# LSTM with residual on 8 cores: fp16 differences in the fine steps, and the general path placed first in the programs

## The chip, the cores and the metric

The kernel runs on one Trainium2 chip, as the same program on its 8 cores, each with 4 of the 32 batch rows. Times are device microseconds of the slowest core. A profiled execution gives one trace; the times read from it are those of the slowest core, core 0.

## The reference, cut to what matters

```
xW = einsum('ntd,dg->ntg', x, Wx) + b          # x: (32, 256, 256), Wx: (256, 1024)
def step((h, c), xw_t):
    a = xw_t + h @ Wh                          # Wh: (256, 1024)
    i, f, o = sigmoid(a[:, 0:256]), sigmoid(a[:, 256:512]), sigmoid(a[:, 512:768])
    g = tanh(a[:, 768:])
    c = f * c + i * g
    h = o * tanh(c)
    return (h, c), h
h starts as the condition (32, 256), c as 0; 256 steps; y = x + all h
```

Everything is float32. Step t needs the h and c of step t-1, so in the reference 256 steps follow one another.

## The kernel before, in words

The 256 steps of time are cut into 16 segments of 16 places, and all segments run at once: with 4 rows a core that makes 64 columns, and hidden units lie on the partitions, in two blocks of 128. A step of the kernel moves every segment by one place. A segment needs the end state of the segment before it, so there are several sweeps over the 16 places: each sweep starts from the end states of the sweep before, shifted by one segment (4 columns; `h_hi`, `h_lo` and `c` have 4 more columns in front, and a step that opens a sweep reads from column 0 instead of 4). `PLAN` (line 59) has four sweeps: sweep 0 does places 8 to 15, sweeps 1 to 3 do all, 56 steps in all, t = 0 to 55. Steps 0 to 19 are coarse: one product of `wh_hi` with `h_hi`, both fp16. Steps 20 to 55 are fine: h and Wh are each split into an fp16 high part and an fp16 rest, and there are three products, hi by hi, lo by hi, hi by lo.

After the last sweep DVE compares the end states of the last two sweeps (lines 799 to 816), PE counts the partitions that agree (line 615), and every engine reads the verdict from SBUF (`if_disagree`, line 286). If a partition disagrees, a general path of 16 further fine sweeps, 256 steps, is run; its instructions lie inside the `If`, between the test and the end of each engine's program.

A step goes round the engines like this. The x part of the gates has been computed ahead into SBUF (`xw_coarse`, or `xw_hi` and `xw_lo` in float32r). PE puts it into three PSUM banks with an identity matrix as weights (`inject`, line 524; IFG0 and IFG1 hold gates i, f and g of the hidden blocks 0 and 1, with 192 columns each, O holds both o gates with 128). A bank can be filled again only when ACT has read it, so `inject` of step t+1 waits, bank by bank, for `tanh_g` of block 0, of block 1, and for `sig_o` of step t (line 534). Then PE adds the products of Wh with h (`gates`, line 540, 128x128 weights by 64 columns; 8 such make up the gates for one block k of h and one pair of parts), 16 matmuls in a coarse step and 48 in a fine one. In a fine step 27 of them stand ahead of the signal that bank IFG0 is complete (`run`, lines 555 to 589), in a coarse step 9. In steps 2 to 20 PE also works off products of x and Wx for later steps (`project`) between the recurrence and `inject`.

ACT turns the banks into `sig_if` and `tanh_g` of each block and `sig_o` (lines 433 to 438). DVE makes f*c (`forget`), i*g (`enter`) and their sum (`next_c`) for each block, in the order forget 0, enter 0, forget 1, then in coarse steps enter 1, sum 0, sum 1 and in fine steps sum 0, enter 1, sum 1. ACT makes `tanh_c` (line 442). DVE writes `h_hi` = fp16(sig_o * tanh_c * 2^14) for both blocks (line 720), which releases PE; in fine steps it also writes the full h of block 1 (line 724) and both `h_lo` (line 729), while POOL computes the full h of block 0 (line 356) and, in the last sweep, y (line 360). SP stores y in six pieces and issues all loads at the start.

All order is written out by hand, with semaphores. Ahead of step 0, PE runs 28 matmuls on a tile of ones (`keep_warm`, line 592), then 16 first products; DVE meanwhile finds the largest weight, from which the scale of Wh comes, through two small matmuls (lines 601 and 604), and `keep_warm(8)` (line 606) covers the time until the scaled weights are ready.

Of the kernel before, what the change touches and what calls it, by code (L numbers as in the profile page):

```python
# [27 lines left out]
P = 128  # L28
# [18 lines left out]
WARM_UP = 28  # L47
# [7 lines left out]
TOLERANCE = 2.0 ** -19  # L55

# [5 lines left out]

class Step:


    def __init__(self, t, sweep, place, coarse, opens, last):
        self.t, self.sweep, self.place = t, sweep, place
        self.coarse = coarse
        self.opens = opens
        self.fine = not coarse  # L70
        self.last = last


def steps_of(plan, t0, sweep0):
    flat = [(n, place) for n, (first, _) in enumerate(plan) for place in range(first, SEG_LEN)]
    steps = [Step(t0 + at, sweep0 + n, place, place < plan[n][1], place == plan[n][0] and sweep0 + n > 0, n == len(plan) - 1)
             for at, (n, place) in enumerate(flat)]
    for step, after in zip(steps, steps[1:]):
        step.fine = step.fine or not after.coarse
    return steps  # L80


MAIN = steps_of(PLAN, 0, 0)
REST = steps_of(GENERAL, len(MAIN), len(PLAN))
FIRST_FINE = next(s.t for s in MAIN if s.fine)
# [4 lines left out]
LAST_SWEEP = len(PLAN) - 1  # L90
# [44 lines left out]
def lstm_residual(nc, x, h0, Wx, Wh, bias, eye, out):  # L135
    ctx = ExitStack()
    with ctx:
# [44 lines left out]
        h_lo = sb("h_lo", [P, BLOCKS, ROWS + COLS], F16)  # L182
        c = sb("c", [P, BLOCKS, ROWS + COLS])
# [9 lines left out]
        agrees = sb("agrees", [P, 2, BLOCKS, COLS - ROWS])  # L193
# [43 lines left out]
        s_hi = [sem(f"h_hi{m}_ready") for m in range(BLOCKS)]  # L237
# [4 lines left out]
        s_stored = sem("y_stored")  # L242
        s_check = sem("comparison_steps")
# [6 lines left out]
        def own(tile, m):  # L250

            return tile[:, m, ROWS:ROWS + COLS]

# [32 lines left out]
        def if_disagree(engine):  # L286
# [7 lines left out]
        def _(sp):  # L294
            sp.dma_start(wx_raw[:, 0], Wx[:, 0]).then_inc(s_wx[0], 16)
# [10 lines left out]
            def store_all(y_before, stores_before):  # L306
                start = 0
                for end in STORE_ENDS:
                    sp.wait_ge(s_y, y_before + end)
                    sp.dma_start(out[:, start:end], y_sb[:, start:end]).then_inc(s_stored, 16)  # L310
                    start = end
                sp.wait_ge(s_stored, 16 * (stores_before + N_STORES))

            store_all(0, 0)
            with if_disagree(sp):
                store_all(SEG_LEN, N_STORES)
# [4 lines left out]
        def _(pool):  # L321
            nc.gpsimd.memset(h_hi[:].bitcast(I32), 0).then_inc(s_zero, 1)
            nc.gpsimd.memset(h_lo[:].bitcast(I32), 0).then_inc(s_zero, 1)
            nc.gpsimd.memset(c[:], 0.0).then_inc(s_zero, 1)

# [23 lines left out]
            def run(steps):  # L349

                for s in steps:
                    number = s.t - FIRST_FINE + 1
                    h_of = h_f32[s.sweep % 2][:, s.place]
                    if s.fine:
                        pool.wait_ge(s_tanh_c[0], s.t + 1)
                        nc.gpsimd.tensor_tensor(h_of[:, 0], sig_o[:, 0], tanh_c[:, 0], ALU.mult).then_inc(s_h[0], 1)  # L356
                    if s.last:
                        pool.wait_ge(s_h[0], number)
                        pool.wait_ge(s_h[1], number)
                        nc.gpsimd.tensor_tensor(y_sb[:, s.place], h_of, x_sb[:, s.place], ALU.add).then_inc(s_y, 1)  # L360

# [7 lines left out]
            with if_disagree(pool):  # L369
                pool.wait_ge(s_stored, 16 * N_STORES)  # L370
                run(REST)
# [4 lines left out]
        def _(act):  # L376
# [22 lines left out]

            act.wait_ge(s_x[1], 16)  # L400
# [24 lines left out]
            unscale = act.alloc_register("unscale")  # L425
            act.reg_load(unscale, un_scale[0:1, 0:1].bitcast(I32))

            def run(steps):
                for s in steps:
                    t = s.t  # L430
                    for m in range(BLOCKS):
                        act.wait_ge(s_ifg[m], t)
                        nc.scalar.activation(sig_if[:, m].rearrange("p f c -> p (f c)"), gate_psum(m)[:, 0:2 * COLS],  # L433
                                             ACT.Sigmoid, scale=unscale).then_inc(s_sig_if[m], 1)
                        nc.scalar.activation(tanh_g[:, m], gate_psum(m)[:, 2 * COLS:3 * COLS], ACT.Tanh,  # L435
                                             scale=unscale).then_inc(s_tanh_g[m], 1)
                    act.wait_ge(s_o, t)
                    nc.scalar.activation(sig_o[:].rearrange("p m c -> p (m c)"), gate_psum(BLOCKS)[:, 0:2 * COLS],  # L438
                                         ACT.Sigmoid, scale=unscale).then_inc(s_sig_o, 1)
                    for m in range(BLOCKS):  # L440
                        act.wait_ge(s_c[m], t + 1)
                        nc.scalar.activation(tanh_c[:, m], own(c, m), ACT.Tanh).then_inc(s_tanh_c[m], 1)  # L442
                    if t == 1:
                        cut_coarse(6, REST_OF_HALF)
                        cut_coarse(5, REST_OF_HALF)
                    if t == 2:
                        cut_coarse(3, REST_OF_HALF)
                        nc.scalar.activation(eye_scaled[:, :], eye_sb[:, :], ACT.Copy, scale=full_scale[:, 0:1]).then_inc(s_eye, 1)
                    for tile in tiles_done(t, full=False):
                        if (tile, WHOLE) in COPIES["act"]:  # L450
                            cut_coarse(tile, WHOLE)
                    for tile in tiles_done(t, full=True):
                        cut_tile(tile)

            run(MAIN[1:])
            with if_disagree(act):
                run(REST)
# [4 lines left out]
        def _(pe):  # L462
# [60 lines left out]

            def inject(s):
# [4 lines left out]
                if s.t in FULL_FROM:  # L529
                    pe.wait_ge(s_eye, 1)  # L530
                    full_copied(pe, FULL_FROM[s.t])
                for bank, regions in enumerate((*R_IFG, R_O)):

                    pe.wait_ge(s_sig_o if regions is R_O else s_tanh_g[bank], s.t)
                    for n, (eye_part, part) in enumerate(parts):
                        nc.tensor.matmul(gate_psum(bank)[:, 0:len(regions) * COLS], eye_part[:, :],  # L536
                                         part[:, s.place, regions[0]:regions[-1] + 1].rearrange("p r c -> p (r c)"),
                                         start=(n == 0), stop=False, skip_group_check=True)

            def gates(s, bank, k, weights, state):  # L540

                start = 0 if s.opens else ROWS
                for at, r in enumerate((*R_IFG, R_O)[bank]):
                    done = nc.tensor.matmul(gate_psum(bank)[:, at * COLS:(at + 1) * COLS], weights[:, k, r], state[:, k, start:start + COLS],  # L544
                                            start=False, stop=False, skip_group_check=True)
                return done

            def high(s, bank, k):
                done = gates(s, bank, k, wh_hi, h_hi)
                return done if s.coarse else gates(s, bank, k, wh_lo, h_hi)  # L550
# [4 lines left out]
            def run(steps):  # L555
                IFG0, IFG1, O = range(GATE_BANKS)
                for at, s in enumerate(steps):
# [5 lines left out]
                    done = high(s, IFG0, 1)  # L563
                    if not s.coarse:
                        gates(s, IFG1, 1, wh_hi, h_hi)
                        pe.wait_ge(s_lo[0], t - FIRST_FINE)
                        low(s, IFG0, 0)
                        pe.wait_ge(s_lo[1], t - FIRST_FINE)
                        done = low(s, IFG0, 1)
                    done.then_inc(s_ifg[0], 1)  # L570
                    if s.coarse:
                        done = high(s, IFG1, 1)
                    else:
                        gates(s, IFG1, 1, wh_lo, h_hi)
                        low(s, IFG1, 0)
                        done = low(s, IFG1, 1)
                    done.then_inc(s_ifg[1], 1)
                    for k in range(BLOCKS):
                        done = high(s, O, k)
                        if not s.coarse:  # L580
                            done = low(s, O, k)
                    done.then_inc(s_o, 1)
                    if t == 1:
                        pe.wait_ge(s_tanh_g[0], t + 1)
                        keep_warm(BRIDGE[0])
                    for tile, kind, k in products_of(t):
                        project(tile, kind, k)
# [3 lines left out]
            pe.wait_ge(s_ones, 1)  # L591
            keep_warm(WARM_UP)
# [16 lines left out]
            pe.wait_ge(s_zero, 3)  # L609
# [4 lines left out]
            pe.wait_ge(s_check, 7)  # L614
            nc.tensor.matmul(psum[0:1, 0, 0:2], all_agree[:, :], ones[:, 0:2], start=True, stop=True,
                             skip_group_check=True).then_inc(s_count, 1)
            with if_disagree(pe):
                inject(REST[0])
# [250 lines left out]
```

## Time and profile before

| | |
|---|---|
| median of 3 runs | 176.52 us (175.92 to 176.93) |
| profiled execution | 178.69 us, of which the span of core 0 is 176.3 us |
| spans of the other cores | 171.6 to 173.9 us |
| granted TensorE clock, mean of core 0 | 0.971 |
| busy | PE 153.0 us, PEld 127.1, DVE 121.7, ACT 95.4, POOL 28.9 |
| loads | HBM read 3.22 MB, written 1.05 MB |

The span is the time from the first to the last instruction; 2.39 us of the profiled execution lie around it. PE is the matmul side of TensorE and PEld its weight loads. A matmul's duration holds its way through the array, so that matmuls that follow each other overlap: what one costs in a stream is the distance between starts. A chain of waits goes back from the last instruction over what released what. Names ending in q are the engines' sequencers, where branches, register loads and semaphore instructions run.

### The profile page before, as it was taken

What the parts mean: (1) busy time and instruction counts of PE and PEld (TensorE: products, weight loads), DVE (VectorE), ACT (ScalarE), POOL (GpSimd) and SP (SyncE); (2) the same over time, 40 slices, a digit from 0 to 9 for tenths busy, and PEclk for the clock granted to TensorE, in tenths of its full rate; (3) what the DMA queues carried; (4) which work ended last, traced back from release to release, by engine and by line L of the source; (5) the groups of instructions that cost most, each with busy time, mean ns of one, the idle gap of its engine ahead of it and who ended that gap; (6) DMA issues with size and microseconds to landing.
All of it is one profiled execution on the core that took longest, in us unless ns stands there. A gap on an engine that the chain in (4) does not pass through costs nothing.

```text
span 176.3 us, 6628 instructions; the slowest of 8 cores (171.6 to 176.3 us)
## 1 busy us (share of the span) xinstructions
PE 153.0 (87%) x2573; PEld 127.1 (72%) x2574; DVE 121.7 (69%) x617; ACT 95.4 (54%) x428; POOL 28.9 (16%) x70
## 2 busy tenths in 40 slices
PE   6957499899999999998999999999999999999900
PEld 2425256577777777997898898988888988989800
DVE  1159949998998787788667667667666676676670
ACT  3027438787777776564644645545546445455420
POOL 1235310000000000101111111011132232322310
PEclk9999659999999999999999999999999999999995
DMA  4996000000000000000000000000000101001110
GB/s 70 230 198 225 8 4 4 0 4 0 4 0 6 0 0 6 4 0 6 4 0 4 4 2 4 4 2 4 6 0 4 63 6 59 6 4 59 33 30 11
DMA packets 2483, 4.73 MB, mean 27 GB/s; under 512 B 528, under 2 KB 1040, under 8 KB 2448
## 3 DMA queue, kind: packets, MB, share of 16 engines
q1 hardware_dynamic: 2448, 4.27, 9.3%
q8 instruction: 21, 0.34, 0.9%
q14 instruction: 14, 0.11, 0.3%
HBM read 3.22 MB, written 1.05 MB: 24 GB/s over the span
## 4 chain that ended last, share of the span: by engine, by line
PE 44%; DVE 35%; ACT 7%; DMA 6%; issue 4%; SPq 0%; DVEq 0%
PE psum L544 24%; PE psum L473 14%; DVE prod L747 8%; DVE c L753 8%; DVE prod L742 7%; DMA wx_raw<-Wx 6%; ACT sig_if L433 6%; DVE h_hi L720 4%; PE psum L536 3%; DVE x_lo L637 3%; PE psum L466 2%; DVE w_max_of L668 1%; ACT tanh_c L442 1%; PE psum L497 1%; DVE xw_coarse L632 1%
## 5 line engine op out<-in xcount | busy, mean ns | idle before, releaser
L544 PE MATMUL psum<-h_hi,wh_hi 128*128 128x64 f16 x880 | 56.6, 194 | 6.9 <-DVE h_hi L720 6.8
L433 ACT ACTIVATE sig_if<-psum 128x128 f32<-128x128 f32 x110 | 30.8, 281 | 44.2 <-PE psum L544 43.9
L544 PEld LDWEIGHTS psum<-h_hi,wh_hi 128*128 128x128 f16 x880 | 41.5, 98 | 12.4 <-DVE h_hi L720 12.2
L544 PE MATMUL psum<-h_hi,wh_lo 128*128 128x64 f16 x576 | 46.3, 192 | 0.0
L742 DVE TENSOR_TENSOR prod<-sig_if,c 128x64 f32<-128x64 f32 x110 | 24.7, 225 | 27.6 <-ACT sig_if L433 27.6
L544 PE MATMUL psum<-h_lo,wh_hi 128*128 128x64 f16 x576 | 36.4, 194 | 0.3 <-DVE h_lo L729 0.2
L442 ACT ACTIVATE tanh_c<-c 128x64 f32<-128x64 f32 x110 | 26.1, 254 | 15.8 <-DVE c L753 7.5
L356 POOL TENSOR_TENSOR h_f<-sig_o,tanh_c 128x64 f32<-128x64 f32 x37 | 13.3, 361 | 117.6 <-ACT tanh_c L442 117.6
L544 PEld LDWEIGHTS psum<-h_hi,wh_lo 128*128 128x128 f16 x576 | 31.5, 97 | 0.0
L536 PE MATMUL psum<-xw_hi,eye_scaled 128*128 128x192 f32 (+1 forms) x108 | 29.8, 310 | 0.0
L720 DVE SCALAR_TENSOR_TENSOR h_hi<-sig_o,tanh_c 128x64 f16<-128x64 f32 x108 | 23.0, 227 | 9.5 <-ACT tanh_c L442 9.5
L544 PEld LDWEIGHTS psum<-h_lo,wh_hi 128*128 128x128 f16 x576 | 27.8, 97 | 0.5 <-DVE h_lo L729 0.5
L536 PE MATMUL psum<-xw_lo,eye_scaled 128*128 128x192 f32 (+1 forms) x108 | 26.5, 274 | 0.0
L435 ACT ACTIVATE tanh_g<-psum 128x64 f32<-128x64 f32 x110 | 25.4, 231 | 0.0
L747 DVE TENSOR_TENSOR prod<-sig_if,tanh_g 128x64 f32<-128x64 f32 x110 | 24.1, 219 | 0.0
L753 DVE TENSOR_TENSOR c<-prod 128x64 f32<-128x64 f32 x110 | 22.7, 221 | 1.4
L473 PE MATMUL psum<-x_hi,wx_hi 128*128 128x512 f32 x64 | 20.7, 421 | 2.6 <-DVE wx_hi L662 1.3
L536 PEld LDWEIGHTS psum<-xw_lo,eye_scaled 128*128 128x128 f32 x108 | 20.5, 190 | 0.0
L536 PEld LDWEIGHTS psum<-xw_hi,eye_scaled 128*128 128x128 f32 x108 | 20.3, 188 | 0.1
L438 ACT ACTIVATE sig_o<-psum 128x128 f32<-128x128 f32 x55 | 15.9, 289 | 0.0
L466 PE MATMUL psum<-ones 128*128 128x512 bf16 x41 | 13.4, 492 | 1.9 <-DVE ones L625 1.4
L473 PEld LDWEIGHTS psum<-x_hi,wx_hi 128*128 128x128 f32 x64 | 10.6, 188 | 4.5 <-DVE wx_hi L662 1.7
(80 smaller groups left out, 162.1 us busy)
## 6 DMA issues: line engine op xcount, KB each, us to landing
wx_raw<-Wx SPq DMA_DIRECT2D x2, 512.0 KB, 8.6
x_sb<-x SPq DMA_DIRECT2D x2, 512.0 KB, 8.6
wh_raw<-Wh SPq DMA_DIRECT2D x4, 256.0 KB, 10.2
y<-y_sb SPq DMA_DIRECT2D x3, 256.0 KB, 2.5
y<-y_sb SPq DMA_DIRECT2D x1, 128.0 KB, 2.5
y<-y_sb SPq DMA_DIRECT2D x2, 64.0 KB, 1.7
eye_sb<-eye SPq DMA_DIRECT2D x1, 64.0 KB, 9.5
bias_sb<-bias SPq DMA_DIRECT2D x1, 4.0 KB, 10.6
```

Source lines behind the costliest of these rows:

```text
L433: nc.scalar.activation(sig_if[:, m].rearrange("p f c -> p (f c)"), gate_psum(m)[:, 0:2 * COLS], ACT.Sigmoid, scale=unscale).then_inc(s_sig ...
L435: nc.scalar.activation(tanh_g[:, m], gate_psum(m)[:, 2 * COLS:3 * COLS], ACT.Tanh, scale=unscale).then_inc(s_tanh_g[m], 1)
L438: nc.scalar.activation(sig_o[:].rearrange("p m c -> p (m c)"), gate_psum(BLOCKS)[:, 0:2 * COLS], ACT.Sigmoid, scale=unscale).then_inc(s_si ...
L442: nc.scalar.activation(tanh_c[:, m], own(c, m), ACT.Tanh).then_inc(s_tanh_c[m], 1)
L466: nc.tensor.matmul(psum[:, 0], ones[:, 0:P], ones[:, :], start=True, stop=True, skip_group_check=True)
L473: return nc.tensor.matmul(to, weights[:, k, r], inputs[:, k, places(half)], start=start, stop=False, skip_group_check=True)
L536: nc.tensor.matmul(gate_psum(bank)[:, 0:len(regions) * COLS], eye_part[:, :], part[:, s.place, regions[0]:regions[-1] + 1].rearrange("p r ...
L544: done = nc.tensor.matmul(gate_psum(bank)[:, at * COLS:(at + 1) * COLS], weights[:, k, r], state[:, k, start:start + COLS], start=False, s ...
L720: nc.vector.scalar_tensor_tensor(own(h_hi, m), sig_o[:, m], H_SCALE, tanh_c[:, m], ALU.mult, ALU.mult).then_inc(s_hi[m], 1)
L742: nc.vector.tensor_tensor(prod[:, m, F], sig_if[:, m, F], c[:, m, state], ALU.mult).then_inc(s_prod[m], 1)
L747: nc.vector.tensor_tensor(prod[:, m, I], sig_if[:, m, I], tanh_g[:, m], ALU.mult).then_inc(s_prod[m], 1)
L753: nc.vector.tensor_tensor(own(c, m), prod[:, m, I], prod[:, m, F], ALU.add).then_inc(s_c[m], 1)
```

## The change

Three things are changed.

1. **Fine steps.** fp16(h) is kept for each place in `h_hat`, written in the sweeps as they go. Steps 0 to 19 write it from DVE (`fresh_h`) and use it as they used `h_hi`. Step 20 has two products, `wh_hi` and `wh_lo` with the fp16 h of step 19. Steps 21 to 55 compute `delta` = fp16(2^14 h - h_hat), with the `h_hat` that an earlier sweep left for the same place (zero in the columns that none has written). PE enters the 32 products of `h_hat` with `wh_hi` and `wh_lo` directly behind each bank's `inject`, a step ahead, and the step itself has 16 products of `delta` with `wh_hi`, 9 of them before IFG0 is complete. The full h of both blocks and both `delta` are on DVE; POOL makes y only. ACT writes `h_hat` anew from the full h, one step late (`renew`). DVE takes the largest delta of each 4 places in the last sweep (`largest_delta`), and that it is below a limit is one more condition of the verdict. All steps use the order enter 1, sum 0, sum 1.
2. **General path.** Its instructions are placed first in each engine's program. Each engine jumps over them at its start, PE after 8 of the 28 warm-up matmuls, DVE after its two first memsets, ACT after its first table load, POOL and SP at once. Behind the verdict stands a compare and branch to the general path, or to the end, which lies directly behind.
3. **POOL** clears two more tiles at the start, of 1088 words a partition each.

```
+DELTA_CHUNK = 4
-WARM_UP = 28
+WARM_ENTRY = 8
+WARM_UP = 20
...
+        def general_path(engine, name):
+            opened[name] = nc.cur_bb
+            engine.br("main_" + name)
+            with nc.body("general_" + name, valid_engines=[engine.engine]):
+                yield
+                engine.br("agreed_" + name)
+            nc.switch_bb("main_" + name)
+
+        def leave_if_agreed(engine, name):
             engine.wait_ge(s_verdict, 1)
-            agreeing = engine.value_load(verdict[0:1, 0:1], min_val=0, max_val=P)
-            return engine.If(agreeing < P)
+            agreeing = engine.alloc_register("agreeing")
+            engine.reg_load(agreeing, verdict[0:1, 0:1])
+            engine.br_lt(agreeing, P, on_true="general_" + name, on_false="agreed_" + name)
+            nc.switch_bb("agreed_" + name, parent=opened[name])
...
+            def renew(s):
+                for m in range(BLOCKS):
+                    act.wait_ge(s_h[m], s.h_count)
+                nc.scalar.activation(h_hat[:, s.place, :, ROWS:ROWS + COLS], h_f32[s.sweep % 2][:, s.place], ACT.Copy,
+                                     scale=H_SCALE).then_inc(s_hat, 1)
...
             def inject(s):
...
+                if s.kind == DELTA_STEP and MAIN[s.t - 1].hat_needed:
+                    pe.wait_ge(s_hat, MAIN[s.t - 1].hat_needed)
                 for bank, regions in enumerate((*R_IFG, R_O)):
                     pe.wait_ge(s_sig_o if regions is R_O else s_tanh_g[bank], s.t)
...
+                    if s.kind == DELTA_STEP:
+                        for k in range(BLOCKS):
+                            for weights in (wh_hi, wh_lo):
+                                gates(s, bank, k, weights, h_hat[:, (s.place - 1) % SEG_LEN])
...
+            def recur(s, bank, k):
+                if s.kind == DELTA_STEP:
+                    return gates(s, bank, k, wh_hi, delta[:, (s.place - 1) % SEG_LEN])
+                done = gates(s, bank, k, wh_hi, h_hat[:, (s.place - 1) % SEG_LEN])
+                return done if s.coarse else gates(s, bank, k, wh_lo, h_hat[:, (s.place - 1) % SEG_LEN])
...
+                    pe.wait_ge(s_hi[0], t)
+                    recur(s, IFG0, 0)
+                    recur(s, IFG1, 0)
+                    pe.wait_ge(s_hi[1], t)
+                    recur(s, IFG0, 1).then_inc(s_ifg[0], 1)
+                    recur(s, IFG1, 1).then_inc(s_ifg[1], 1)
+                    recur(s, O, 0)
+                    recur(s, O, 1).then_inc(s_o, 1)
...
+            def delta_h(s, m):
+                dve.wait_ge(s_h[m], s.h_count)
+                nc.vector.scalar_tensor_tensor(own(delta[:, s.place], m), h_f32[s.sweep % 2][:, s.place, m], H_SCALE,
+                                               own(h_hat[:, s.place], m), ALU.mult, ALU.subtract).then_inc(s_hi[m], 1)
...
+                    else:
+                        full_h(s, 0)
+                        full_h(s, 1)
+                        if s.hat_needed:
+                            dve.wait_ge(s_hat, s.hat_needed)
+                        delta_h(s, 0)
+                        delta_h(s, 1)
```

## Rows read from the trace of the kernel before

**Rows 1.** The page: shares of the chain that ended last.

```profile
PE 44%; DVE 35%; ACT 7%; DMA 6%; issue 4%; SPq 0%; DVEq 0%
```

**Rows 2.** The chain of waits in order of time: start us, us, what.

```profile
71.66 1.42 PE psum L544 x48
73.07 0.78 PE psum L473 x3
73.85 0.24 PE psum L497 x10
...
75.67 0.29 ACT sig_if L433
...
140.26 0.29 ACT sig_if L433
...
167.01 0.29 ACT sig_if L433
```

**Rows 3.** Timeline, a fine step: start us, us, engine line op out<-in xcount [idle before].

```profile
139.55 0.35 DVE L729 SCALAR_TENSOR_TENSOR h_lo<-h_f,h_hi 128x64 f16<-128x64 f32 x2
...
140.43 0.22 ACT L435 ACTIVATE tanh_g<-psum 128x64 f32<-128x64 f32 x1
...
140.70 0.35 PE L536 MATMUL psum<-xw_hi,eye_scaled 128*128 128x192 f32 x1
...
140.90 0.27 PE L536 MATMUL psum<-xw_lo,eye_scaled 128*128 128x192 f32 x1
```

**Rows 4.** Timeline, two coarse steps, the second with PE full.

```profile
26.88 0.28 ACT L433 ACTIVATE sig_if<-psum 128x128 f32<-128x128 f32 x1
...
28.30 0.37 DVE L720 SCALAR_TENSOR_TENSOR h_hi<-sig_o,tanh_c 128x64 f16<-128x64 f32 x2 [0.19 <-ACT tanh_c L442]
...
50.50 0.63 PE L544 MATMUL psum<-h_hi,wh_hi 128*128 128x64 f16 x16
...
50.97 0.28 ACT L433 ACTIVATE sig_if<-psum 128x128 f32<-128x128 f32 x1 [0.23 <-PE psum L544]
```

**Rows 5.** Timeline of PE alone, inject between products of fp16 weights.

```profile
73.96 0.34 PE L536 MATMUL psum<-xw_hi,eye_scaled 128*128 128x192 f32 x1
74.13 0.27 PE L536 MATMUL psum<-xw_lo,eye_scaled 128*128 128x192 f32 x1
...
74.55 0.28 PE L536 MATMUL psum<-xw_lo,eye_scaled 128*128 128x128 f32 x1
74.66 0.27 PE L544 MATMUL psum<-h_hi,wh_hi 128*128 128x64 f16 x3
```

**Rows 6.** Lines L289, L290, L137: sequencer instructions, ns min/median/max, first and last start.

```profile
L289 SPq TENSOR_LOAD <-verdict x1: 462/462/462, 171.6 to 171.6; - x1
...
L290 PEldq COMPARE_BRANCH  x1: 3905/3905/3905, 172.0 to 172.0; - x1
...
L137 SPq DRAIN  x1: 7/7/7, 172.6 to 172.6; - x1
...
L137 DVEq DRAIN  x1: 57/57/57, 175.9 to 175.9; - x1
```

**Rows 7.** Timeline of the front, up to the first products of step 1.

```profile
1.45 8.20 PE L466 MATMUL psum<-ones 128*128 128x512 bf16 x28 [1.45 <-DVE ones L625]
...
19.42 0.27 PE L601 MATMUL psum<-eye_sb,row_pow 128*1 128x128 bf16 x1 [2.73 <-DVE row_pow L693]
...
20.57 3.19 PE L466 MATMUL psum<-ones 128*128 128x512 bf16 x7 [0.33 <-issue]
...
22.43 0.34 DVE L680 SCALAR_TENSOR_TENSOR h_hi<-sig_o,tanh_c 128x64 f16<-128x64 f32 x2
...
23.99 0.26 PE L544 MATMUL psum<-h_hi,wh_hi 128*128 128x64 f16 x1
```

**Rows 8.** Busy time by stretch: PE, PEld, DVE, ACT, POOL, PEclk, DMA share, GB/s.

```profile
8.00:10.00 2.00, 1.65 (x8) 0.56 (x6) 1.10 (x1) 0.63 (x1) 2.00 (x1) 1.00 1.01 270
```

**Rows 9.** Groups of instructions by line: count | busy, mean ns | idle before.

```profile
L668 DVE TENSOR_REDUCE w_max_of<-wh_raw 128x1 f32<-128x512 f32 x4 | 2.5, 670 | 0.0
```

More of the change, by code:

```diff
@@ L69, in __init__ @@
         self.opens = opens
-        self.fine = not coarse
         self.last = last
-def steps_of(plan, t0, sweep0):
-    flat = [(n, place) for n, (first, _) in enumerate(plan) for place in range(first, SEG_LEN)]
-    steps = [Step(t0 + at, sweep0 + n, place, place < plan[n][1], place == plan[n][0] and sweep0 + n > 0, n == len(plan) - 1)
-             for at, (n, place) in enumerate(flat)]
+        self.fresh = False
+        self.h_count = 0
+        self.hat_count = 0
+        self.hat_needed = 0
@@ new lines, in steps_of @@
+def steps_of(plan, t0, sweep0, general):
+    flat = [(n, place) for n, (first, _) in enumerate(plan) for place in range(first, SEG_LEN)]
+    steps = []
+    for at, (n, place) in enumerate(flat):
+        kind = GENERAL_STEP if general else COARSE_STEP if place < plan[n][1] else DELTA_STEP
+        if kind == DELTA_STEP and steps[-1].coarse:
+            kind = DIRECT_STEP
+        steps.append(Step(t0 + at, sweep0 + n, place, kind, place == plan[n][0] and sweep0 + n > 0, n == len(plan) - 1))
@@ L78, in steps_of @@
     for step, after in zip(steps, steps[1:]):
-        step.fine = step.fine or not after.coarse
+        step.fresh = after.kind in (COARSE_STEP, DIRECT_STEP)
     return steps
-MAIN = steps_of(PLAN, 0, 0)
-REST = steps_of(GENERAL, len(MAIN), len(PLAN))
-FIRST_FINE = next(s.t for s in MAIN if s.fine)
+MAIN = steps_of(PLAN, 0, 0, False)
+REST = steps_of(GENERAL, len(MAIN), len(PLAN), True)
+LAST_SWEEP = len(PLAN) - 1
+EXACT = [s for s in MAIN + REST if not s.fresh]
+for number, s in enumerate(EXACT):
+    s.h_count = number + 1
@@ L304, in _ @@
             sp.dma_start(x_sb[:, places(0)], x[:, places(0)]).then_inc(s_x[0], 16)
[L306 to L312, printed above, removed]
             store_all(0, 0)
-            with if_disagree(sp):
-                store_all(SEG_LEN, N_STORES)
+            leave_if_agreed(sp, "sp")
             sp.nop()
@@ L424, in _ @@
             act.wait_ge(s_scale, 6)
-            unscale = act.alloc_register("unscale")
             act.reg_load(unscale, un_scale[0:1, 0:1].bitcast(I32))
[L428 to L453, printed above, removed]
             run(MAIN[1:])
-            with if_disagree(act):
-                run(REST)
+            leave_if_agreed(act, "act")
             act.nop()
@@ L522, in project @@
                     done.then_inc(s_tile if full else s_coarse_tile, 1)
+            IFG0, IFG1, O = range(GATE_BANKS)
             def inject(s):
@@ L548, in high, with run_general @@
             def high(s, bank, k):
-                done = gates(s, bank, k, wh_hi, h_hi)
-                return done if s.coarse else gates(s, bank, k, wh_lo, h_hi)
+                gates(s, bank, k, wh_hi, h_hi)
+                return gates(s, bank, k, wh_lo, h_hi)
             def low(s, bank, k):
                 return gates(s, bank, k, wh_hi, h_lo)
-            def run(steps):
-                IFG0, IFG1, O = range(GATE_BANKS)
+            def run_general(steps):
                 for at, s in enumerate(steps):
@@ L591, in _ @@
             pe.wait_ge(s_ones, 1)
+            keep_warm(WARM_ENTRY)
+            with general_path(pe, "pe"):
+                inject(REST[0])
+                run_general(REST)
             keep_warm(WARM_UP)
@@ L657, in _ @@
+            end = MAIN[-1]
+            with general_path(dve, "dve"):
+                dve.wait_ge(s_y, SEG_LEN)
+                for m in range(BLOCKS):
+                    high_h(end, m)
+                    low_h(end, m)
+                run(REST)
             dve.wait_ge(s_wx[0], 16)
```

328 lines of the change are left out of this document (193 added, 135 removed).

## The prediction, as made before the changed kernel ran

> **What bounds the kernel now.** First the page's chain shares [rows 1]: 44% PE, 35% DVE, 7% ACT. That is a ring through three engines, not one full engine. Then the chain in order of time [rows 2]: from the first `sig_if` of step 21 (75.67) to that of step 55 (167.01) are 34 steps in 91.34 us, 2.69 each, so the fine steps are half of the span. Then the timeline of one of them [rows 3] for what stands in the ring: after `h_lo` PE finishes bank IFG0, ACT starts `sig_if` at 140.26, `tanh_g` of block 0 starts at 140.43 and lasts 0.22, and at 140.70, 0.44 after `sig_if` began, PE may enter the next step's x part. In the kernel before PE then has only six matmuls and waits for h; the ring is 27 matmuls, ACT, DVE, ACT, DVE. Last the sequencer's rows at the end [rows 6]: PE's compare and branch takes 3.9 us, from 172.0 to 175.9, and the span ends at 176.3 with nothing computed after 171.2.
>
> **The change, part by part.**
>
> *Ring through DVE, fine steps.* A coarse step has already the new order and the new 9 matmuls ahead of IFG0. With PE full, its first matmul is at 50.50 and `sig_if` at 50.97: 0.47 [rows 4]. From `sig_if` at 26.88 to the start of the pair of `h_hi` at 28.30 are 1.42, and a pair takes 0.37, of which 0.14 is the distance of the starts. The new step has two pairs there, full h then delta. Full h 0 starts at +1.42, full h 1 at +1.56, delta 0 at +1.70, delta 1 at +1.84; a single one of this size lasts 0.37 - 0.14 = 0.23, the last is done at +2.07, and PE sees it at about +2.1. If PE has by then done the six products of block 0, three remain and 0.2 for the drain (0.47 less 9 times 0.029): about 2.4 for this ring, 0.3 less than now.
>
> *Ring through PE.* It becomes the longer one, and this is the step on which I stake most. PE cannot enter bank IFG0 before `tanh_g` is out: +0.44 [rows 3]. Then it has x parts in float32 and 32 products of `h_hat`, and only after them the delta products. A fp16 product costs 1.42/48 = 0.0296 [rows 2]. The float32 matmuls are dearer, and the change breaks them from one run of six into three pairs, each between fp16 products. Such a switch is in [rows 5]: from the first of a pair (73.96, which is 0.025 behind the fp16 product before it) to the second 0.17, and 0.11 from the last float32 one (128 columns) to the next fp16. From idle the first distance is 0.20 [rows 3]. I take 0.29 to 0.30 for a pair from the last fp16 start to the next one, 0.26 to 0.27 of it added. So the phase is 0.29 + 12 x 0.03 for IFG0, 0.29 + 0.35 for IFG1, 0.26 + 0.24 for O: 1.79 or 1.8. The ring is 0.44 + 1.8 + 0.47 = 2.70 a step. Delta 1 at +2.1 is there before PE begins with delta 0 at +2.24, so DVE no longer sets the time. 34 x 2.70 = 91.8 against 91.34: **+0.5 us**. Bounds: if a pair cost only two loads in a stream, 0.22 instead of 0.27 added, the step is 2.55 (-4.6 us); if switching costs another 0.03 each, 2.80 (+3.9). I take 2.70, as both sides of the switch are there [rows 3, 5].
>
> The page "TensorE: Matmul & The Clock Gate" of the Trainium skill (section Weight-path perf modes) says that fast weight load is off for FP32 weights and measured about twofold. By that, the loads of the pairs would be twice the fp16 ones, a pair would be set by its columns, and the step would come near the ring through DVE, rival A's time below. Rows 5 speak against it: 0.11 and 0.17 where fp16 has 0.03.
>
> *What lies beside this ring.* `renew`, one activation of the size of `sig_if` (0.28 [rows 4]), starts on ACT behind `tanh_c`, at about +1.55, and the next `sig_if` is due at +2.70: free. If the ring were 2.4, still free. `largest_delta` reduces 544 elements, 0.67 us for 512 [rows 9], behind delta 1 on DVE: until +2.8, while the next forget is due behind a `sig_if`, at 2.70 + 0.28. Free, four times; without that cover 0.3 each. POOL loses the full h of block 0, and what it delayed once in step 40 is in the 91.34. The wait of `inject` on `h_hat` is for a renewal 16 steps old, that of DVE too; queued behind them would be everything of PE and DVE, but both have long been met.
>
> *Steps 0 to 19.* The same instructions into another tile: 0.
>
> *Step 20 and its follower.* Now, from 71.66: 48 products 1.42, then 0.78, 0.24, inject, and `sig_if` at 75.67, 4.01 in all [rows 2]. Then: 32 products 0.94, 0.78, 0.24, the long inject phase 1.8, 0.47: 4.23. **+0.2 us.**
>
> *End.* The branch over the general body goes away. Now PE comes out of it at 175.9, DVE drains at 175.9 and SP, whose general body is six stores and which has its verdict at 171.6 + 0.46, at 172.6 [rows 6]: the jump over a short body costs some tenths at most, one over a long body 3.8. With the end directly behind the branch, SP is last, and the span ends 0.3 behind it, as now behind the others: 172.9 instead of 176.3, and 0.1 less as SP's own jump goes. Behind the last sum DVE has the full h of block 0 more (0.14) and the sum of block 1 comes as much sooner in the new order. **-3.5 us**. Bounds: 0, if a branch to the next block costs the same as the long one, and -3.9.
>
> *Front.* The jump of 3.9 moves here. SP's is over its short body: 0.1. POOL, DVE and ACT wait for loads until 7 us and later, and start again before. POOL's two larger memsets have no row of their size; even 3 us of them end before DVE's first sum, near 18 us, needs them. PE is the case: its 8 warm-up matmuls are through at 1.45 + 8 x 0.43 = 4.9, the jump ends at 8.8, and the remaining 20 take at least 6.4 (10 at 0.43 and 10 at 0.21, as 28 took 8.2 [rows 7]): 15.2 instead of 9.7. The first products (4.0 us of matmuls) end at 19.2, the three matmuls behind them at 19.9, so L601 comes 0.5 later than 19.42. But PE has then no gap and comes to `keep_warm(8)` at full clock: 1.7 us instead of the 3.4 which end at 23.6 now [rows 7], and the recurrence waits for `h_hi` only: 22.8 - 19.42 = 3.4 behind L601, so 23.4 instead of 23.99. That is -0.6. The DMA queues are full in this stretch [rows 8], and what a fetch takes beside them no row shows. With 2 us more the same sum is +1.4, with 4 more +3.5; with a faster jump -0.9. I take **+0.5 us**, between the first two.
>
> The page "Runtime: NRT & Kernel Launch" of the Trainium skill (Instruction fetch mechanics) says a taken branch whose target is outside the fetched window stalls for a DMA fetch. By it the end is free and each engine with a long body pays at the front, which is what rows 6 make me expect; the time by it is the sum below, or rival D's if the fetch is slow.
>
> **Sum.** +0.5 + 0.2 - 3.5 + 0.5 = -2.3 us: the profiled execution of 178.69 becomes 176.4. It lies 2.17 above the median of the runs; the same difference from 176.52 gives **174.2 us**.
>
> **Rivals.**
>
> *A. The ring through DVE sets the step, 2.45.* If PE's phase is hidden, 34 x 2.45 = 83.3, -8.0 instead of +0.5: 165.7 us. For it: DVE and ACT are in the chain for 42% now. Against: 32 products and three pairs must stand between `tanh_g` and the delta, and that is 1.8 by [rows 2, 3, 5]. Chance 0.12.
>
> *B. Switching is dearer, 2.85 a step.* Between float32 and fp16 weights PE loses 0.05 more at each of three places than rows 5 show. 34 x 2.85 = 96.9, +5.6 instead of +0.5: 179.3 us, slower. It decides from 2.79 on, where the other terms are eaten up and 0.9 us more. For it: rows 5 have only one switch back, with 128 columns before it. Chance 0.11.
>
> *C. The end gives nothing.* The fall-through is fetched as the jump was, and the front pays all the same: 176.52 + 0.5 + 0.2 + 0.5 = 177.7 us, slower. Against: SP's short jump [rows 6]. Chance 0.07.
>
> *D. The front is dear.* PE's jump waits behind the loads, 4 us more: +3.5 instead of +0.5, 177.2 us, no change. Rows 8 show the queues at 1.01. Chance 0.12.
>
> **How the numbers follow.** My forecast has 0.58, with a range of its own from 171 to 176.5. About 0.5% (0.9 us) is what a measurement of this kernel can tell from no change. Faster: A 0.12, the forecast 0.53, a little of D 0.03: 0.68. Within: 0.05 of the forecast, 0.09 of D, 0.02 of C: 0.16. Slower: B 0.11, C 0.05: 0.16. The range for 8 in 10 takes in D and most of the way to A: 168.5 to 177.5.
>
> **What would show it.** In the changed trace: (1) fine steps 2.70 apart by `sig_if`, with idle time on PE only between the last delta product and `inject`, 0.44 each, put down to ACT, and none before the delta products; (2) DVE's delta 1 done before PE starts delta 0; if PE waits for DVE there, A holds; (3) the gap from float32 to fp16 in each bank, 0.11 to 0.14; (4) compare and branch of PE under 0.2 us and SP last to drain; (5) PE idle from 4.9 to 8.8 at the front, or longer, and the recurrence of step 1 near 24.5. The forecast is wrong if the distance of the steps is under 2.6 or over 2.8, or if the front moves by more than 2 us.

## The result

The changed kernel takes 176.19 us (median of 20 runs, 175.19 to 176.77), the kernel before 177.0 (20 runs, 175.78 to 178.64). The ratio is 0.9954, with a 95% interval of 0.9934 to 0.9974: faster by 0.8 us, or 0.5%. The forecast was 2.3 us. In a few executions of the runs below one die shows a lower granted clock and the time is longer; the ratios leave those out. The profiled execution of the changed kernel took 176.05 us with a span of 174.3, on core 1 this time; 178.69 and 176.3 were those of before. That pair shows 2.6 us of difference and flatters the change: 178.69 was above every one of the 20 runs of before that the ratio rests on.

The page of the changed kernel, its shares of the chain:

```profile
span 174.3 us, 6536 instructions; the slowest of 8 cores (171.3 to 174.3 us)
...
PE 76%; ACT 9%; DVE 8%; issue 6%; DVEq 0%
```

Before it was 44% PE and 35% DVE [rows 1]. DVE has 8% left: PE's own work has taken its place in the chain.

The first `sig_if` of step 21, of two steps in the middle and of step 55, in the timeline of the changed kernel (columns as in [rows 3]):

```profile
74.92 0.28 ACT L462 ACTIVATE sig_if<-psum 128x128 f32<-128x128 f32 x1 [1.42 <-PE psum L612]
...
104.97 0.28 ACT L462 ACTIVATE sig_if<-psum 128x128 f32<-128x128 f32 x1 [1.00 <-PE psum L612]
...
107.70 0.28 ACT L462 ACTIVATE sig_if<-psum 128x128 f32<-128x128 f32 x1 [1.00 <-PE psum L612]
...
168.90 0.28 ACT L462 ACTIVATE sig_if<-psum 128x128 f32<-128x128 f32 x1 [1.27 <-PE psum L612]
```

34 steps take 168.90 - 74.92 = 93.98 us, where they took 91.34 [rows 2]. So the stage that was to stay even lost 2.6 us. The step between the two in the middle has 2.73. Its PE side, from the same timeline, PE alone:

```profile
105.41 0.35 PE L600 MATMUL psum<-xw_hi,eye_scaled 128*128 128x192 f32 x1 [0.28 <-ACT tanh_g L464]
105.61 0.27 PE L600 MATMUL psum<-xw_lo,eye_scaled 128*128 128x192 f32 x1
105.72 0.26 PE L612 MATMUL psum<-h_hat,wh_hi 128*128 128x64 f16 x3
...
106.08 0.34 PE L600 MATMUL psum<-xw_hi,eye_scaled 128*128 128x192 f32 x1
...
106.37 0.26 PE L612 MATMUL psum<-h_hat,wh_hi 128*128 128x64 f16 x3
...
106.73 0.31 PE L600 MATMUL psum<-xw_hi,eye_scaled 128*128 128x128 f32 x1
106.87 0.28 PE L600 MATMUL psum<-xw_lo,eye_scaled 128*128 128x128 f32 x1
106.99 0.23 PE L612 MATMUL psum<-h_hat,wh_hi 128*128 128x64 f16 x2
...
107.23 0.25 PE L612 MATMUL psum<-delta,wh_hi 128*128 128x64 f16 x3
```

Read it as the ring: `sig_if` 104.97, `inject` 105.41 (0.44 later, put down to `tanh_g`), delta products 107.23 (1.82 later), next `sig_if` 107.70 (0.47). Each pair of float32 matmuls stands 0.31, 0.29 and 0.26 ahead of the fp16 product behind it.

PE does not wait for `delta` here: the last two products of `h_hat` begin at 107.17 and the first of `delta` at 107.23. Later steps are slower. The chain in order of time around step 45 of the changed kernel:

```profile
138.20 0.28 ACT sig_if L462
138.48 0.12 ACT tanh_g L464
138.60 0.14 issue
138.74 0.44 PE psum L600 x2
...
141.00 0.28 ACT sig_if L462
```

2.80 apart, and `inject` begins 0.54 behind `sig_if` instead of 0.44, of which 0.14 is "issue": PE waits for nothing that the profile shows. The first pair is then 0.28 ahead of its fp16 product (138.74 to 139.02 in the timeline) instead of 0.31, so of the 0.10 about 0.06 stay in the step. From step 37 on all steps are so (2.79 on every core).

The end, sequencer instructions of the changed kernel (columns as in [rows 6]):

```profile
L335 PEldq COMPARE_BRANCH  x1: 94/94/94, 173.7 to 173.7; - x1
...
L159 DVEq DRAIN  x1: 17/17/17, 173.8 to 173.8; - x1
...
L159 SPq DRAIN  x1: 7/7/7, 174.0 to 174.0; - x1
```

PE's branch took 3905 ns [rows 6] and takes 94. From the last `sig_if` to the end of the span were 9.1 us (median of the cores) and are 5.4: 3.7 less.

And the front, where the same sequencer shows where the jump went:

```profile
L324 DVEq COMPARE_BRANCH  x1: 47/47/47, 0.8 to 0.8; - x1
L324 ACTq COMPARE_BRANCH  x1: 32/32/32, 1.4 to 1.4; - x1
L324 PEldq COMPARE_BRANCH  x1: 6807/6807/6807, 1.5 to 1.5; - x1
```

```profile
1.45 3.59 PE L526 MATMUL psum<-ones 128*128 128x512 bf16 x8 [1.45 <-DVE ones L711]
...
8.33 7.30 PE L526 MATMUL psum<-ones 128*128 128x512 bf16 x20 [3.29 <-issue]
...
15.28 4.00 PE L533 MATMUL psum<-x_hi,wx_hi 128*128 128x512 f32 x16
...
19.94 0.22 PE L689 MATMUL psum<-eye_sb,row_pow 128*1 128x128 bf16 x1
...
20.63 1.90 PE L526 MATMUL psum<-ones 128*128 128x512 bf16 x8
```

(The second fence is the timeline.) PE's sequencer comes to the jump at 1.5 us, long before the eight matmuls in front of it are done, and is held until 8.3 (5.04 to 8.33 idle). The first `sig_if` of step 1 comes at 20.1 to 24.7 us in the cores of before (median 21.7) and at 21.0 to 23.9 in those of the changed kernel (median 22.4). The slowest core of the one profiled execution of before, core 0, was late at the front.

### The profile page after: what moved, and what is told of

Read it like the earlier page. It is cut to its first block, busy times and chain, and to the rows that moved or that the text cites. A ratio compares the mean times of both kernels' runs of the same rounds, so it can differ in the third digit from the quotient of the medians.

```text
span 174.3 us, 6536 instructions; the slowest of 8 cores (171.3 to 174.3 us)
## 1 busy us (share of the span) xinstructions
PE 150.5 (86%) x2558; PEld 124.7 (72%) x2558; DVE 115.8 (66%) x585; ACT 93.7 (54%) x448; POOL 17.9 (10%) x35
## 4 chain that ended last, share of the span: by engine, by line
PE 76%; ACT 9%; DVE 8%; issue 6%; DVEq 0%
PE psum L612 30%; PE psum L600 22%; PE psum L533 16%; PE psum L526 7%; ACT sig_if L462 6%; ACT tanh_g L464 2%; DVE xw_coarse L718 1%; PE psum L557 1%; DVE prod L796 1%; DVE prod L791 1%; ACT tanh_c L471 1%; DVE x_lo L723 1%; DVE c L802 1%; DVE h_hat L751 1%; DVE ones L711 0%
## 5 line engine op out<-in xcount | busy, mean ns | idle before, releaser
L612 PE MATMUL psum<-h_hat,wh_hi 128*128 128x64 f16 x880 | 55.9, 193 | 1.1 <-DVE h_hat L751 1.1
L600 PE MATMUL psum<-xw_hi,eye_scaled 128*128 128x192 f32 (+1 forms) x108 | 35.0, 325 | 11.2 <-ACT tanh_g L464 11.2
L612 PE MATMUL psum<-h_hat,wh_lo 128*128 128x64 f16 x576 | 42.4, 192 | 0.0
L612 PEld LDWEIGHTS psum<-h_hat,wh_hi 128*128 128x128 f16 x880 | 40.3, 97 | 2.7 <-DVE h_hat L751 1.9
L612 PEld LDWEIGHTS psum<-h_hat,wh_lo 128*128 128x128 f16 x576 | 31.0, 97 | 0.0
L612 PE MATMUL psum<-delta,wh_hi 128*128 128x64 f16 x560 | 22.1, 192 | 0.0
L612 PEld LDWEIGHTS psum<-delta,wh_hi 128*128 128x128 f16 x560 | 18.8, 97 | 0.0
L746 DVE TENSOR_TENSOR h_f<-sig_o,tanh_c 128x64 f32<-128x64 f32 x72 | 13.4, 225 | 6.5 <-ACT tanh_c L471 6.3
L526 PEld LDWEIGHTS psum<-ones 128*128 128x128 bf16 x42 | 4.7, 123 | 13.1 <-issue 9.6
L757 DVE SCALAR_TENSOR_TENSOR delta<-h_f,h_hat 128x64 f16<-128x64 f32 x70 | 12.5, 220 | 0.0
```

What stands on the lines that cost most here:

```text
L526: nc.tensor.matmul(psum[:, 0], ones[:, 0:P], ones[:, :], start=True, stop=True, skip_group_check=True)
L746: nc.vector.tensor_tensor(h_f32[s.sweep % 2][:, s.place, m], sig_o[:, m], tanh_c[:, m], ALU.mult).then_inc(s_h[m], 1)
```

## The experiments

All ratios are to the kernel before, run on the same chip in the same job.

**The general path alone, at the front.** The kernel before with this part only (the jump for SP, POOL, ACT and DVE in the same way, `general_path` ahead of each program):

```
-WARM_UP = 28
+WARM_ENTRY = 8
+WARM_UP = 20
-            with if_disagree(pe):
+            leave_if_agreed(pe, "pe")
```

> The kernel before with only the general path moved to the front of each program (PE jumps after 8 of its 28 warm-ups); steps as before. Theory: the end is 3.7 us shorter and the front of the slowest core about 0 to 1 us longer, so 2.7 to 3.7 us faster than before (ratio 0.979 to 0.985). Rival (the front eats what the end gives): the front of the slowest core is 3 us or more longer, ratio 0.995 to 1.0.

Measured: 0.9795 (0.9744 to 0.9846), 173.49 us. As the theory has it: the part alone is worth 3.6 us against the 176.98 of before in the same job. Its trace has the end at 5.5 us behind the last `sig_if`, and the first `sig_if` of step 1 at 21.4 to 24.9 us, median 23.0.

**The delta steps alone, general path at the end.** The changed kernel with `general_path` and `leave_if_agreed` replaced by the `If` of before, and 28 warm-ups.

> The changed kernel with the general path back inside the test at the end (28 warm-ups in one run); the delta steps stay. Theory: the fine steps are bound by PE's ring, 2.73 us a step and 2.79 from step 37, and cost 2.6 us over 34 steps, and step 20 0.4: 3 us slower than before (ratio 1.015 to 1.02). Rival (the delta steps are neutral, as forecast, and the front is what eats the gain): ratio 1.00 to 1.005.

Measured: 1.016 (1.0108 to 1.0213), 179.92 us: the delta steps cost 2.9 us. Its trace says the same: 94.2 us for the 34 steps instead of 91.3. The two parts together, -2.05% and +1.6%, give the -0.46% of the whole. The rival, that the steps are even and the front eats the gain, falls.

**The wait for the renewed h_hat, moved to DVE.**

```
-                if s.kind == DELTA_STEP and MAIN[s.t - 1].hat_needed:
-                    pe.wait_ge(s_hat, MAIN[s.t - 1].hat_needed)
...
-                        if s.hat_needed:
-                            dve.wait_ge(s_hat, s.hat_needed)
+                        if MAIN[t + 1].hat_needed:
+                            dve.wait_ge(s_hat, MAIN[t + 1].hat_needed)
```

> The changed kernel, but PE's own wait for the renewed h_hat is gone: DVE waits for one renewal more ahead of its delta, which PE waits for anyway. Theory: the 2.79 of steps 37 on is a second semaphore wait in PE's sequencer between tanh_g and inject; the steps return to 2.73, 19 times 0.06 = 1.2 us less than the changed kernel (ratio to before about 0.988). Rival (the 0.06 comes from POOL's y or from ACT's renew in the last sweeps): steps stay at 2.79, ratio 0.995.

Measured: 0.9874 (0.9805 to 0.9943), 174.52 us, and 2.73 in all steps (steps 41 to 55: 2.728 against 2.791, median of the cores). The intervals of the two ratios just touch, so it is the distance of the steps that carries this. One step of its last sweep:

```profile
140.04 0.28 ACT L462 ACTIVATE sig_if<-psum 128x128 f32<-128x128 f32 x1 [1.20 <-PE psum L610]
...
140.48 0.36 PE L598 MATMUL psum<-xw_hi,eye_scaled 128*128 128x192 f32 x1 [0.28 <-ACT tanh_g L464]
```

0.44 again. POOL's y and ACT's `renew` are unchanged in it, so neither is the cause.

**A wait that is always met, added.** The kernel just shown, with this line ahead of `inject` in steps 21 to 36:

```
+                if s.kind == DELTA_STEP and s.t <= 36:
+                    pe.wait_ge(s_zero, 5)
```

> The kernel of e3_wait_by_dve with one more semaphore wait on PE ahead of inject in steps 21 to 36, on a semaphore that has had its final value since the start. Theory (a second wait costs PE's sequencer 0.06 even when it is met): these steps are 2.79 apart instead of 2.73, and steps 37 on stay at 2.73. Rival (only the wait on the renewed h_hat costs, because ACT signals it late): 2.73 throughout.

Measured: steps 26 to 36 at 2.792, steps 41 to 55 at 2.728 (the edit turned the two halves round). It is the wait instruction, whatever it waits for. The waits of `inject` on `tanh_g` and `sig_o` that stand as instructions of their own, in the changed kernel (line 598) and in the kernel with the wait moved (the same line, 596 there):

```profile
L598 PEldq EVENT_SEMAPHORE  x24: 51/51/293, 23.1 to 166.5; - x24
...
L596 PEldq EVENT_SEMAPHORE  x5: 51/51/289, 22.7 to 80.4; - x5
```

24 against 5: 19 more, one for each of the 19 steps of 2.79. So where a second wait stands ahead of the one on `tanh_g`, an instruction of 51 ns appears on the line of `tanh_g`'s wait. That it can only be passed once `tanh_g` is out, so that its price falls in the ring, is my reading of it; no row shows its time beside that of `tanh_g`. It fits `inject`, which begins later behind `tanh_g` by 0.10.

**Two sets of gate banks.** The kernel with the wait moved, and a second set of banks for the odd steps from step 25 on:

```
+SECOND_SET = max(FULL_FROM) + 1
+        def gate_psum(bank, t):
+            other = SECOND_SET <= t < len(MAIN) and t % 2
+            return psum[:, bank + (GATE_BANKS if other else 0), 0:3 * COLS]
...
+                    if not SECOND_SET <= s.t < len(MAIN):
                         pe.wait_ge(s_sig_o if regions is R_O else s_tanh_g[bank], s.t)
```

> As the run before it, and from step 25 on odd steps use three other PSUM banks for the gates, so that inject does not wait for tanh_g of the step before. Theory: the ring through PE loses its wait of 0.44 (2.73 - 0.44 = 2.29), the ring through DVE (2.1 from sig_if to the delta on PE, and about 0.33) sets the step: 2.45, so 30 steps lose 0.28 each, 8.4 us: ratio 0.94. Rival (PE is held by something that two sets do not remove, such as dearer matmuls, or DVE's chain is longer than I think): the step stays over 2.6, ratio 0.97 or more.

Measured: 0.948 (0.9431 to 0.953), 167.68 us; steps of 2.46 up to 36, of 2.50 in the last sweep. The chain of one such step:

```profile
138.10 0.15 DVE prod L792
...
138.92 0.27 ACT tanh_c L473
139.19 0.03 issue
139.21 0.28 DVE h_f L747 x2
139.50 0.04 issue
139.54 0.23 DVE delta L758
139.78 0.05 issue
139.82 0.45 PE psum L613 x9
140.27 0.02 issue
140.29 0.29 ACT sig_if L464
```

It is rival A's ring, through DVE, and it appears at rival A's size as soon as PE no longer waits for `tanh_g`. That shows what the changed kernel was bound by.

**One switch of weights less.** The kernel with the wait moved and one set of banks; the x parts of IFG1 and O stand together, the `h_hat` products of both behind them:

```
-                    if s.kind == DELTA_STEP:
+                    if s.kind == DELTA_STEP and bank != 1:
+                        for of in (range(1) if bank == 0 else range(1, 3)):
...
-                                gates(s, bank, k, weights, h_hat[:, (s.place - 1) % SEG_LEN])
+                                    gates(s, of, k, weights, h_hat[:, (s.place - 1) % SEG_LEN])
```

> The kernel of e3_wait_by_dve with the x parts of banks IFG1 and O in one run of four float32 matmuls, and the h_hat products of both banks behind it: two switches between float32 and fp16 weights a step instead of three. Theory (a switch costs, as in the trace of before: a run of six is 0.1 shorter than three pairs): 0.03 to 0.06 less a step, 2.67 to 2.70, 1 to 2 us in all, ratio to before 0.976 to 0.982. Rival (the switch costs nothing by itself, the loads do): 2.73, ratio 0.987.

Measured: 0.9756 (0.9697 to 0.9815), 172.84 us; 2.654 a step instead of 2.728. The switch is a cost of its own, 0.074, somewhat over what was expected. Here too the distance of the steps shows it, as the intervals of the ratios overlap.

**PE's jump ahead of all warm-ups.** The changed kernel with `WARM_ENTRY = 0`.

> The changed kernel with PE's jump ahead of all warm-ups (0 before it, 20 behind). Theory (the front of the cores with a slow jump is bound by PE, whose warm-ups end at 15 us): PE is through its warm-ups by about 11.5, the front of the slowest core is 1 to 2 us shorter and the other cores unchanged: ratio 0.985 to 0.99. Rival (the front is bound by the loads): 0.995, as the changed kernel.

Measured: 0.9954 (0.9927 to 0.9981), 176.25 us. My theory falls. PE came back from its jump at 6.7 to 8.6 us, as when eight matmuls stood before it (6.6 to 9.7). The sequencer row says why: in both kernels the jump begins at 1.4 to 1.5 us (here core 4, the slowest).

```profile
L324 PEldq COMPARE_BRANCH  x1: 7147/7147/7147, 1.4 to 1.4; - x1
```

**Fewer warm-ups behind the jump.** The changed kernel with `WARM_UP = 8`.

> The changed kernel with 8 warm-up matmuls behind PE's jump instead of 20 (8 before it stay). Theory (on the cores with the slow front PE comes back from its jump at 8.3 to 9.6, and 20 warm-ups at 0.43 or 0.21 and 16 products then hold up everything until 19.4 to 20): PE is through its products by 17 even if some of them run at 1.2 GHz, the front is bound by the loads and DVE again, the slowest core's first sig_if of step 1 comes at 22 to 22.5 instead of 23.9: ratio 0.987 to 0.991. Rival (the products at the lower clock take back what the warm-ups saved, and the scale matmuls behind them too): ratio 0.995 to 1.0.

Measured: 0.9948 (0.9923 to 0.9974), 176.65 us: no change. The rival was right. On core 1, one of the two slowest, a stretch by engine (columns as in [rows 8]) and the chain:

```profile
18.00:20.00 2.00, 0.36 (x2) 0.17 (x2) 1.63 (x8) 0.94 (x4) 0.61 (x1) 0.50 0.05 18
```

```profile
5.55 10.45 DMA wh_raw<-Wh
...
20.09 3.53 PE psum L526 x8
```

The chain now goes through the loads, and PE is idle from 15.8 to 19.3. It then stands at the lower level, 1.2 GHz, and the 8 matmuls of `keep_warm(8)` take 3.53 us in the chain where the changed kernel had 1.90. What PE does not lose ahead of the products it loses behind them.

**Everything that helped.** Two sets of banks, and:

```
-WARM_ENTRY = 8
+WARM_ENTRY = 0
...
-                        if MAIN[t + 1].hat_needed:
-                            dve.wait_ge(s_hat, MAIN[t + 1].hat_needed)
+                        if t % 4 == 3 and MAIN[min(t + 4, MAIN[-1].t)].hat_needed:
+                            dve.wait_ge(s_hat, MAIN[min(t + 4, MAIN[-1].t)].hat_needed)
...
                     recur(s, IFG0, 0)
-                    recur(s, IFG1, 0)
+                    if s.kind != DELTA_STEP:
+                        recur(s, IFG1, 0)
                     pe.wait_ge(s_hi[1], t)
                     recur(s, IFG0, 1).then_inc(s_ifg[0], 1)
+                    if s.kind == DELTA_STEP:
+                        recur(s, IFG1, 0)
```

> The kernel of e4_two_sets with three more edits: PE's jump ahead of all warm-ups; DVE waits for renewals only in every fourth step, for four at a time; in the delta steps PE does the products of bank IFG0 for both blocks of h before those of IFG1. Theory: with the ring through DVE as the bound, the waits give back the 0.05 of steps 36 on (0.7 us in all) and the order 0.03 to 0.04 in each of 30 steps (1.0 us), the front 1 us: 2.42 a step, ratio 0.93. Rival (PE's ring of 2.3 is the bound again as soon as DVE's falls, or the order makes bank IFG1 late): 2.46 to 2.50 a step, ratio 0.945.

Measured: 0.9341 (0.9303 to 0.9379), 165.36 us, 2.42 a step up to 36 and 2.43 in the last sweep. The 0.05 of the last sweep is gone, but for one step in four. Its chain, over three microseconds of the last sweep, names PE alone:

```profile
139.53 0.25 PE psum L601 x2
139.79 0.92 PE psum L613 x24
```

But 24 products in a stream cost 24 x 0.0296 = 0.71, not 0.92. The timeline of the same step has the rest:

```profile
139.73 0.36 DVE L761 SCALAR_TENSOR_TENSOR delta<-h_f,h_hat 128x64 f16<-128x64 f32 x2
...
139.81 0.22 PE L613 MATMUL psum<-h_hat,wh_lo 128*128 128x64 f16 x2
...
140.01 0.69 PE L613 MATMUL psum<-delta,wh_hi 128*128 128x64 f16 x16
```

The two last products of `h_hat` take 0.06, and PE enters the first of `delta` 0.14 after that. It comes 0.28 behind the start of delta on DVE, exactly as in the kernel with two sets of banks (139.54 to 139.82 above). So PE still waits for DVE, in an idle that the chain does not name, and the ring through DVE is still the bound.

**The same with 8 warm-ups on either side of the jump.**

> The kernel of e8_all with 8 warm-ups before PE's jump and 8 behind it. Theory: 1 us less than e8_all at the front of the slowest core, ratio about 0.928. Rival: as e8_all, 0.934, or up to 0.5 us more.

Measured: 0.9321 (0.9288 to 0.9353), 164.91 us. It can't be told from the one before.

**The same, with one run of float32 matmuls a step.** The `h_hat` products of all banks stand in a loop of their own behind the x parts of all three.

> The kernel of e11_all_short with the x parts of all three gate banks in one run of six float32 matmuls and the 32 h_hat products behind them. In e8_all the chain of the delta steps lies on PE alone, 2.41 a step. Theory (the ring through DVE is hardly shorter: 2.45 in e4_two_sets less 0.04 of the new order): PE's ring falls to 2.3 and DVE's shows at 2.40 to 2.41, with PE idle again ahead of the delta products; ratio as e11_all_short, 0.93. Rival (only PE bounds): 2.30 a step, 3 us less, ratio 0.915.

Measured: 0.9297 (0.925 to 0.9343), 165.05 us, 2.416 and 2.434 a step. PE's work became shorter and the step did not: PE's idle ahead of the `delta` products grew from 0.14 to 0.24, `delta` products again begin 0.27 behind the start of delta on DVE, and the chain now names DVE (`h_f`, `delta`, `prod`: 53% of three microseconds). I had taken the bound of `e8_all` for PE's; it was DVE's ring in both, and at 2.42 to 2.43 it is what this form of the step comes to.

## Why the prediction was wrong

**The step that failed** is the term of the fine steps, "+0.5 us" for 34 steps at 2.70. They cost 2.6 us on the two profiled cores; by the run with the delta steps alone the steps with all that belongs to them cost 2.9, where the forecast had 0.7 with step 20. Two things were mis-sized:

1. *A wait that has long been met was taken to cost nothing.* "The wait of `inject` on `h_hat` is for a renewal 16 steps old ... both have long been met" is true, and still it costs 0.063 a step, 19 times, 1.2 us. The forecast counted what the wait waits for, not the instruction. Two runs show it, one that takes the wait away and one that adds one elsewhere; the ratio fell from 0.9954 to 0.9874 with it.
2. *The ring was 2.73, not 2.70.* The parts were 0.44, 1.82 and 0.47 where I had 0.44, 1.79 and 0.47; the 0.03 lies in the first pair (0.31 instead of 0.29) and in the products. Times 34 that is 1.0 us. In a recurrence three hundredths of a microsecond a step are as much as the change gained in all.

With 2.73 and 2.79 the sum would have been 2.1 us poorer, and -0.2 in place of -2.3. The range for 8 in 10 held 176.19, but the size of the change was less than half of the forecast, and the chance of "within 0.5%" had only 0.16.

**What held.** That PE's ring takes the place of DVE's; the 0.44 ahead of `inject`, put down to `tanh_g`; and (3) of my list, from the last float32 matmul of a pair to the fp16 product 0.11 for the first pair and 0.12 for the others. `renew`, `largest_delta` and POOL's lost work changed nothing that can be seen. From the `sig_if` of step 19 to that of step 21 it became 0.1 longer, where 0.2 was forecast for step 20.

**The reason I gave for the dear pairs** does not hold as it stands. "0.11 and 0.17 where fp16 has 0.03" sets float32 matmuls of 128 and 192 columns against fp16 ones of 64. Two more starts of the run of six in [rows 5], and the weight loads on the page of the changed kernel (mean ns behind the comma):

```profile
74.35 0.28 PE L536 MATMUL psum<-xw_lo,eye_scaled 128*128 128x192 f32 x1
74.47 0.24 PE L536 MATMUL psum<-xw_hi,eye_scaled 128*128 128x128 f32 x1
```

```profile
L612 PEld LDWEIGHTS psum<-h_hat,wh_hi 128*128 128x128 f16 x880 | 40.3, 97 | 2.7 <-DVE h_hat L751 1.9
...
L600 PEld LDWEIGHTS psum<-xw_hi,eye_scaled 128*128 128x128 f32 x108 | 20.5, 189 | 14.8 <-issue 9.2
```

Within the run a float32 matmul of 192 columns costs 0.11 to 0.12 and one of 128 columns 0.08 (74.47 to 74.55), so the number of columns counts for part of it; the first after fp16 has 0.17, and the last before fp16, of 128 columns, 0.11. It is these two ends that a pair pays each time, 0.07 to 0.09 together by these rows, and the run with one switch less gives 0.074. The page "TensorE: Matmul & The Clock Gate" of the Trainium skill (section Weight-path perf modes) has fast weight load off for FP32 weights and measured about twofold. The durations of the loads agree with that, 189 against 97 ns. What I worked out from it, that the step would come near DVE's ring, did not come: with one set of banks it stayed between 2.65 and 2.79.

**The end** gave 3.7 us instead of 3.5, with SP last to drain, as written. Rival C falls: the branch takes 94 ns. The page "Runtime: NRT & Kernel Launch" of the Trainium skill (Instruction fetch mechanics) has the stall for a taken branch whose target is outside the fetched window. By it the end would be free, and the trace agrees, with 94 ns.

**The front** came out near its "+0.5" by two errors that cancel. I had the jump begin behind the eight matmuls, at 4.9, and last 3.9 us. It begins at 1.5, when the matmuls ahead of it are still to be done, and lasts 5.1 to 7.7 us over the eight cores; 8.3 in place of 8.8 is what comes of it. Rival D, that the jump is dearer at the front, was right as to the jump and wrong as to the price. That it is the loads that make it dearer is not shown by a run of its own; that it is not the code jumped over is, as the run with the path alone has 5.4 to 7.7 with the general path that took 3.3 to 3.9 at the end. Over the eight cores of the profiled executions the median of the first `sig_if` of step 1 is 0.7 us later, and 1.4 in the run with the path alone; the spread between the cores, 3 to 4 us in either kernel, is larger than this. I also read the front from core 0 of one execution, whose cast of `wx_raw` to `wx_hi`, behind the last weights' load, began at 12.55 us where the other seven have 9.3 to 10.9. For a term of the front one core of one execution is no base.

**Rivals A and B.** Neither was the case: 2.73 (2.79 with the wait) lies between 2.45 and 2.85. A is what was hidden behind PE's wait, as the two sets of banks showed.

What stays open: how much of the 0.8 us belongs to the front in the median over executions. Only one execution of each kernel has a trace, and the runs that changed the front alone could not be told from the changed kernel.

## What to carry to other kernels

Work moved ahead of time is only ahead if the place where it goes is free: here 32 products went "a step ahead" into banks that ACT still held, so they came to lie in the ring, and only a second set of banks made the idea pay (0.948 against 0.9874 with the wait moved alone, and 0.93 with the rest). In a loop of short steps count each wait as an instruction, above all one that stands ahead of the wait that comes last, and put several into one where they are met anyway. Where code is moved from the end to the front, it takes a price away at the end (3.7 us here) and sets one down where the loads are, so look at the sequencer's row for when the jump really begins. And where a chain names one engine alone, compare its pieces with what they cost in a stream: 0.92 for 24 products instead of 0.71 was a wait for another engine.

## What the runs showed of the hardware that I had not expected

- A met semaphore wait, added ahead of the one that comes last, costs 0.063 us a step on PE, and an instruction of 51 ns appears; on DVE, ahead of the delta, the same costs 0.05 (2.46 against 2.50 a step with two sets of banks, gone when it stands in every fourth step only).
- A jump of PE's sequencer over a long body takes 3.3 to 3.9 us at the end and 5.1 to 7.7 at the front, beside the loads (eight cores each, before and changed); it begins while matmuls that stand ahead of it are still queued, so their number changes nothing.
- One switch from fp16 to float32 weights and back costs 0.07 us beyond the matmuls.
- Jumps of ACT and DVE at the front show 0.03 and 0.05 us in their rows. Whether that is all of their price is open: at the end of the kernel before DVE's branch shows 0.07 us, and its drain comes only at 175.9 [rows 6]. At the front their next work begins with their loads (DVE's first cast at 6.90 on core 1, ACT's at 9.44, both put down to DMA), so a price below that would not be seen. The branch of DVE in the kernel before:

```profile
L290 DVEq COMPARE_BRANCH  x1: 72/72/72, 172.1 to 172.1; - x1
```
